# Nine more down products from high and low parts, other units for GpSimd's low parts and for the tanh gates, and all steps re-placed

## The diff under test

Three tables say per group which units have a native down product, whose low part GpSimd makes, and which gates are computed by Tanh. `NATIVE` goes from 105 to 96 entries, `TANH` from 53 to 48. `LOW_ON_POOL` goes from 95 to 107 entries; only those that are not in `NATIVE` make a low part, 64 before and 68 after, so of the 176 low parts GpSimd now makes 68 and VectorE 108. `FILL` (numbers of filler matmuls at twelve places of the opening) goes from 29 to 27 in sum. Nearly every slot tuple on the four engines has other numbers, by a few slots as a rule; the sizes, buffers, waits and operations stay.

```diff
 NATIVE = (
     (1, 9),
     (1, 12, 16),
-    (1, 2, 3, 5, 6, 9, 10, 11, 13, 15),
-    (1, 2, 3, 4, 7, 9, 10, 11, 12, 13, 14, 15),
-    (1, 3, 4, 5, 7, 9, 10, 11, 12, 13, 15),
+    (1, 2, 5, 6, 9, 10, 11, 12, 13),
+    (1, 2, 3, 4, 5, 7, 9, 10, 11, 12, 13, 14, 15),
+    (3, 4, 5, 7, 9, 10, 11, 12, 15, 16),
     (1, 4, 6, 7, 8, 9, 10, 11, 12, 13),
-    (1, 3, 5, 7, 9, 13, 15, 16),
-    (1, 3, 5, 7, 9, 13, 15),
+    (1, 3, 5, 7, 9, 15, 16),
+    (1, 5, 7, 9, 13, 15),
+    (1, 3, 5, 7, 9, 11, 16),
+    (1, 3, 5, 7, 9),
     (1, 3, 5, 7, 9, 11, 15, 16),
-    (1, 3, 5, 7, 9, 16),
-    (1, 3, 5, 7, 9, 11, 15, 16),
-    (1, 5, 7, 9, 11, 13, 15, 16),
+    (1, 7, 9, 11, 16),
     (1, 3, 7, 11, 13),
-    (3, 7, 16),
-    (9,),
-    (3, 11, 13),
+    (3, 7),
+    (3, 9),
+    (11, 13),
 )
 LOW_ON_POOL = (
-    (0, 1, 2, 4, 5, 6, 8, 9, 11, 14, 15),
-    (3, 7, 8, 9, 10, 11, 13, 14, 15),
-    (1, 9, 10, 14),
-    (4, 6, 9, 14),
-    (3, 6, 7, 9, 10, 14, 16),
-    (1, 5, 10, 12, 14),
-    (5, 6, 9, 10, 11, 15),
-    (0, 3, 6, 7, 8, 12),
-    (2, 6, 7, 10, 11, 12),
-    (0, 1, 4, 6, 7, 8, 10, 12),
-    (1, 9, 10, 12),
-    (3, 6),
-    (3, 12, 13, 14),
-    (1, 4, 7, 9, 12, 14, 16),
-    (0, 3, 4, 5, 13, 14, 15),
-    (1, 6, 7, 9, 13),
+    (0, 1, 2, 4, 5, 7, 8, 11, 14, 15),
+    (1, 2, 3, 7, 8, 9, 10, 11, 13, 14, 15),
+    (13, 14),
+    (2, 3, 5, 6, 7, 9, 10, 13),
+    (1, 6, 7, 9, 10, 11, 13, 14, 16),
+    (4, 5, 8, 9, 10, 12, 13, 14),
+    (2, 6, 10, 11, 15),
+    (0, 3, 6, 8, 12),
+    (6, 9, 10, 11, 12, 15),
+    (0, 1, 4, 6, 7, 8, 9, 12),
+    (7, 9, 10, 12, 15, 16),
+    (3, 6, 7, 9, 16),
+    (2, 12, 13, 14),
+    (1, 4, 6, 7, 9),
+    (0, 2, 3, 4, 5, 9, 11, 13, 14, 15, 16),
+    (6, 7, 9, 13),
 )
 HIDDEN = 5
 HALVES = 3
@@ -87,24 +87,24 @@
 
 TANH = (
     (0, 1, 4, 8, 11, 12, 13),
-    (11,),
+    (9,),
     (12, 13),
     (2, 8, 12, 13),
     (4, 6, 12, 13),
     (12, 13),
-    (3, 6, 7, 10, 15),
+    (6, 10, 12, 15),
     (8,),
-    (3, 4, 14, 15),
+    (3, 4, 15),
     (10, 15),
     (0, 2, 4, 9, 15),
-    (5, 16),
-    (4, 10, 11, 12),
-    (6, 8, 10, 16),
-    (0, 3, 12),
-    (0, 1, 8),
+    (5, 13, 16),
+    (10, 11, 12),
+    (5, 7, 16),
+    (3,),
+    (1, 8, 11),
 )
 
-FILL = (13, 2, 3, 3, 1, 1, 0, 5, 0, 0, 1, 0)
+FILL = (13, 4, 4, 0, 0, 0, 0, 6, 0, 0, 0, 0)
...
@@ GpSimd, prologue of the next group @@
-                if slot == (27, 25, 28, 17, 23, 19, 21, 27, 50, 27, 37, 26, 43, 25, 40, 38)[q]:
+                if slot == (26, 29, 40, 19, 19, 19, 20, 27, 42, 28, 41, 23, 47, 23, 53, 31)[q]:
                     pool.wait_ge(sig["r_xT"], q + 1)
@@ TensorE, attention and turning of a group's output @@
-                if slot == (2, 15, 22, 24, 30, 28, 30, 33)[n]:
+                if slot == (2, 12, 20, 20, 32, 28, 32, 35)[n]:
                     if n < 2:
                         keep_clock(FILL[3 + n])
...
-                    if slot == (22, 15, 25, 20, 16, 18, 22, 16, 19, 16, 17, 13, 16, 23, 16, 22)[g]:
+                    if slot == (22, 14, 13, 13, 16, 13, 20, 16, 15, 13, 13, 19, 20, 21, 14, 32)[g]:
                         out_turn(g, out_bank(it), it.pro)
```

More of the change, by code:

```diff
@@ L577, in weights_step @@
                 w1, w3 = w_stage[:, 0:PAIRS, :], w_stage[:, PAIRS:2 * PAIRS, :]
-                if slot == (12,)[0]:
+                if slot == (14,)[0]:
                     low_quarter(0, w1l, w1, w1h, 1)
-                if slot == (15,)[0]:
+                if slot == (21,)[0]:
                     low_quarter(0, w3l, w3, w3h, 2)
-                if slot == (27,)[0]:
[L583 to L588, removed]
+                if slot == (26,)[0]:
+                    low_quarter(1, w1l, w1, w1h, 1)
+                if slot == (23,)[0]:
+                    low_quarter(1, w3l, w3, w3h, 2)
+                if slot == (16,)[0]:
+                    low_quarter(2, w1l, w1, w1h, 1)
+                if slot == (27,)[0]:
                     low_quarter(2, w3l, w3, w3h, 2)
-                if slot == (12,)[0]:
+                if slot == (21,)[0]:
                     low_quarter(3, w1l, w1, w1h, 1)
-                if slot == (21,)[0]:
+                if slot == (33,)[0]:
                     low_quarter(3, w3l, w3, w3h, 2)
+                if slot == (38,)[0]:
+                    low_quarter(0, w2l, w2_stage, w2h, 3)
                 if slot == (34,)[0]:
-                    low_quarter(0, w2l, w2_stage, w2h, 3)
-                if slot == (36,)[0]:
                     low_quarter(1, w2l, w2_stage, w2h, 3)
-                if slot == (28,)[0]:
+                if slot == (34,)[0]:
                     low_quarter(2, w2l, w2_stage, w2h, 3)
-                if slot == (35,)[0]:
+                if slot == (34,)[0]:
                     low_quarter(3, w2l, w2_stage, w2h, 3)
@@ L630, in channel_step @@
             def channel_step(m, slot):
-                if slot == (39, 37, 42, 51, 37, 48, 49, 21)[m]:
+                if slot == (47, 38, 42, 52, 42, 43, 43, 18)[m]:
                     kept(pool, m)
@@ L634, in channel_step @@
                         .then_inc(sig["f_x"], 1)
-                if slot == (16, 16, 17, 19, 16, 15, 8, 17)[m]:
+                if slot == (16, 15, 15, 16, 17, 17, 6, 17)[m]:
                     rsqrt(a_rs[:, :], a_ve[:, :], "f_ve", m + 1, "f_rstd")
-                if slot == (21, 31, 21, 28, 22, 30, 17, 27)[m]:
+                if slot == (21, 30, 21, 29, 21, 30, 17, 26)[m]:
                     pool.wait_ge(sig["f_h"], m + 1)
@@ L692, in att_step @@
             def att_step(n, slot):
-                if slot == (0, 13, 13, 10, 24, 20, 20, 21)[n]:
+                if slot == (0, 11, 14, 9, 23, 18, 24, 23)[n]:
                     if n > 0:
@@ L702, in att_step @@
                     act.activation(a_xT[:, 0:S], pu[:, :], ACT.Copy).then_inc(sig["a_xT"], 1)
-                if slot == (0, 13, 22, 29, 30, 31, 34, 34)[n]:
+                if slot == (2, 13, 30, 19, 31, 29, 34, 35)[n]:
                     act.wait_ge(sig["a_gps"], n + 1)
                     act.activation(a_g[:, :], pv[:, :], ACT.Copy).then_inc(sig["a_g"], 1)
-                if slot == (7, 17, 30, 27, 34, 31, 35, 38)[n]:
+                if slot == (6, 15, 26, 22, 36, 32, 32, 36)[n]:
                     act.wait_ge(sig["a_vps"], n + 1)
                     act.activation(wide(a_v[:, :, :]), pu[:, :], ACT.Copy).then_inc(sig["a_v"], 1)
-                if slot == (1, 25, 32, 32, 35, 33, 36, 38)[n]:
+                if slot == (2, 27, 32, 30, 38, 33, 36, 37)[n]:
                     att_exp(n, 0, (0, 1), (0, P))
-                if slot == (3, 28, 38, 34, 36, 36, 38, 39)[n]:
+                if slot == (8, 32, 38, 33, 39, 36, 38, 39)[n]:
                     turn_probs(n, 0, 3)
-                if slot == (2, 35, 41, 36, 39, 39, 41, 39)[n]:
+                if slot == (2, 32, 41, 36, 39, 39, 39, 39)[n]:
                     att_exp(n, 1, (2,), (0,))
-                if slot == (7, 35, 42, 41, 42, 43, 43, 43)[n]:
+                if slot == (8, 33, 44, 41, 42, 41, 42, 42)[n]:
                     turn_probs(n, 1, 3)
-                if slot == (4, 37, 43, 43, 43, 43, 43, 43)[n]:
+                if slot == (6, 38, 44, 44, 44, 43, 42, 44)[n]:
                     att_exp(n, 2, (3,), (0,))
-                if slot == (13, 39, 47, 45, 46, 50, 47, 48)[n]:
+                if slot == (10, 39, 46, 48, 45, 47, 45, 53)[n]:
                     turn_probs(n, 2, 4)
@@ L761, in time_begin @@
             def time_begin(m, slot, q):
-                if slot == (11, 13, 15, 12, 11, 9, 11, 7)[m]:
+                if slot == (13, 13, 13, 12, 10, 9, 13, 8)[m]:
                     vectors_loaded()
@@ L807, in channel_step @@
                                    scale=vec[:, LN2_W:LN2_W + 1]).then_inc(sig["f_h"], 1)
-                if slot == (32, 40, 33, 41, 32, 41, 41, 38)[m]:
+                if slot == (31, 40, 34, 40, 32, 39, 39, 37)[m]:
                     relu_square(m, 0, pv)
-                if slot == (35, 41, 35, 41, 36, 38, 39, 41)[m]:
+                if slot == (35, 44, 36, 41, 36, 41, 44, 40)[m]:
                     act.wait_ge(sig["f_rec"], m + 1)
                     act.activation(f_tr, pu[:, :], ACT.Tanh, scale=0.5).then_inc(sig["f_tr2"], 1)
-                if slot == (35, 42, 36, 42, 33, 42, 43, 41)[m]:
+                if slot == (33, 44, 36, 43, 34, 43, 44, 41)[m]:
                     relu_square(m, 1, pv)
-                if slot == (41, 43, 43, 44, 42, 43, 45, 44)[m]:
+                if slot == (43, 44, 41, 44, 43, 43, 45, 45)[m]:
                     relu_square(m, 2, pu)
-                if slot == (44, 45, 44, 45, 43, 43, 46, 45)[m]:
+                if slot == (45, 47, 46, 45, 43, 46, 47, 46)[m]:
                     relu_square(m, 3, pv)
@@ L859, in first_step @@
             def first_step(slot):
-                if slot == (33,)[0]:
+                if slot == (28,)[0]:
                     unit(0, 0)
-                if slot == (36,)[0]:
+                if slot == (32,)[0]:
                     unit(0, 1)
```

(92 more changed lines are left out.)

126 lines of the change are left out of this document (63 added, 63 removed).

## What the kernel has to compute

```python
def swiglu(x, w1, w2, w3):
    return jax.nn.silu(x @ w1) * (x @ w3) @ w2
...
    scores = jax.nn.softmax(xf @ Wg, axis=-1)
    weights, indices = jax.lax.top_k(scores, TOP_K)
...
    for e in range(E):
...
        out = swiglu(xg, W1[e], W2[e], W3[e]) * w[:, None]
        y = y.at[tok].add(out)
    z = swiglu(xf, Ws1, Ws2, Ws3)
    return (y + z).reshape(B, S, D)
x = L0_attn_a_embeddings
x = x + _L0_attn_a_ref(_layernorm(x, axis=-1), ...)
x = x + _L0_ffn_ref(_layernorm(x, axis=-1), ...)
x = x + _L0_attn_b_ref(_layernorm(x, axis=-1), ...)
x = x + _L0_ffn_ref(_layernorm(x, axis=-1), ...)
```

## Where the time went without the edit

| what | value |
|---|---|
| median of three runs | 801.7 us (801.7 to 802.19) |
| profiled execution: its time, its span | 801.74 us, 800.0 us |
| TensorE (PE) busy | 791.5 us, 99% of the span |
| VectorE (DVE) busy | 629.6 us, 79% |
| ScalarE (ACT) busy | 555.8 us, 69% |
| GpSimd (POOL) busy | 617.1 us, 77% |
| units with a native down product, with a split one | 105, 167 |
| low parts by GpSimd, by VectorE (in the trace) | 64, 103 |
| mean granted TensorE clock | 1.0 |

### One profiled run, no edit

One profiled execution on the slowest core, in us unless ns is written; L12 is line 12 of the kernel. 1 busy time (PEld: TensorE's weight loads), 2 busy tenths in 40 slices (PEclk: granted clock), 3 DMA queues, 4 the chain that ended last, 5 costly groups with the idle time before them and its releaser, 6 DMA issues.

```text
span 800.0 us, 12594 instructions
## 1 busy us (share of the span) xinstructions
PE 791.5 (99%) x3779; PEld 603.8 (75%) x3779; DVE 629.6 (79%) x1516; ACT 555.8 (69%) x1016; POOL 617.1 (77%) x491
## 2 busy tenths in 40 slices
PE   8899999999999999999999999999999999999998
PEld 5687887777777776777778777887778778788785
DVE  5757755998897987987788887889689799766764
ACT  3577786867858777789675866759575765777553
POOL 7596878658758778688887878877886777968885
PEclk9999999999999999999999999999999999999999
DMA  9252525324244241452425424263452534524552
GB/s 323 68 137 49 127 53 135 80 69 109 56 106 119 57 120 52 109 133 57 118 57 131 108 64 112 56 156 95 109 120 59 116 67 109 119 66 97 124 133 63
DMA packets 49331, 80.73 MB, mean 101 GB/s; under 512 B 3280, under 2 KB 14544, under 8 KB 48880
## 3 DMA queue, kind: packets, MB, share of 16 engines
q1 hardware_dynamic: 48976, 79.72, 41.4%
q10 hardware_dynamic: 288, 0.20, 0.1%
HBM read 75.19 MB, written 4.72 MB: 100 GB/s over the span
## 4 chain that ended last, share of the span: by engine, by line
PE 97%; DVE 1%; ACT 1%; DMA 1%; issue 0%; POOL 0%; DVEq 0%; ACTq 0%
PE py L982 11%; PE pa L954 8%; PE pb L954 8%; PE pa L958 8%; PE pb L958 8%; PE pa L955 8%; PE pb L955 8%; PE py L987 5%; PE py L989 5%; PE py L988 5%; PE pu L1219 4%; PE pq L1176 2%; PE pu L1085 2%; PE pv L1061 2%; PE pu L1075 1%; PE pu L919 1%
## 5 line engine op out<-in xcount | busy, mean ns | idle before, releaser
L551 POOL TENSOR_TENSOR m_h<-m_v,m_wb 128x512 f32<-128x512 f32 x254 | 356.9, 1415 | 117.0 <-DVE m_v L1345 58.2
L687 ACT ACTIVATE m_th<-pa 128x512 f32<-128x512 f32 x219 | 129.5, 594 | 108.9 <-PE pa L958 107.9
L1345 DVE TENSOR_TENSOR m_v<-m_th,pb 128x512 f32<-128x512 f32 x205 | 138.8, 680 | 38.1 <-ACT m_th L687 21.3
L954 PE MATMUL pa<-m_xh,w1h 128*128 128x512 f32 x272 | 142.8, 525 | 0.0
L384 DVE TENSOR_TENSOR m_hl<-m_h,m_hh 128x512 fp32r<-128x512 f32 x103 | 90.4, 877 | 42.1 <-ACT m_hh L850 41.6
L954 PE MATMUL pb<-m_xh,w3h 128*128 128x512 f32 x272 | 116.1, 427 | 0.0
L850 ACT ACTIVATE m_hh<-m_h 128x512 fp32r<-128x512 f32 x167 | 104.5, 626 | 14.8 <-POOL m_h L551 12.6
L958 PE MATMUL pa<-m_xl,w1h 128*128 128x512 f32 x272 | 107.0, 393 | 0.0
L958 PE MATMUL pb<-m_xl,w3h 128*128 128x512 f32 x272 | 107.0, 393 | 0.0
L955 PE MATMUL pb<-m_xh,w3l 128*128 128x512 f32 x272 | 106.4, 391 | 0.0
L955 PE MATMUL pa<-m_xh,w1l 128*128 128x512 f32 x272 | 106.4, 391 | 0.0
(11 more groups left out here) (282 smaller groups left out, 1655.3 us busy)
## 6 DMA issues: line engine op xcount, KB each, us to landing
m_wb<-w_scratch SPq DMA_DIRECT2D x126, 512.0 KB, 6.5
x_sb<-in_x SPq DMA_DIRECT2D x8, 256.0 KB, 6.9
m_wb<-in_w SPq DMA_DIRECT2D x2, 1024.0 KB, 7.3
x_out<-x_sb SPq DMA_DIRECT2D x7, 256.0 KB, 6.5
u_scratch<-t_u SPq DMA_DIRECT2D x6, 256.0 KB, 2.1
t_u<-u_scratch SPq DMA_DIRECT2D x6, 256.0 KB, 2.8
f_kk<-in_w SPq DMA_DIRECT2D x1, 1024.0 KB, 10.0
w_scratch<-r_wT SPq DMA_DIRECT2D x16, 64.0 KB, 1.5
```

Source lines behind the costliest of these rows:

```text
L551: pool.tensor_tensor(hidden(g, p), gated(g, p), m_wb[:, p % (GRING * GP), :], ALU.mult).then_inc(sig["m_h"], 1)
L687: ins = act.activation(m_th[:, p % 2, :], pa[p % 2][:, :], ACT.Silu)
L954: pe.matmul(ps[:, :], high[:, p, :], xh, start=True, stop=False)
L1345: dve.tensor_tensor(gated(g, p), m_th[:, r, :], pb[r][:, :], ALU.mult).then_inc(sig["m_v"], 1)
```

## Timing with the edit

The kernel needs nearly the same time, 0.28% less.

The changed kernel takes 800.05 us (median of ten runs, 799.79 to 800.65) against 802.14 us for the kernel before (ten runs, 801.7 to 802.86). The ratio is 0.9972 with a 95% interval of 0.9964 to 0.9981: 2.1 us shorter, clear of noise.

A forecast was written before the change was run, and what follows sets the result against it. TensorE, busy for 791.5 of 800.0 us, was taken to bound the kernel. From 801.7 us, 1.6 us for nine down products gave 800.1, and a 0.2 us lean for the opening 799.9 us, between 797.4 and 802.6.

The forecast's parts named there:

- The price per unit: Down products on TensorE: each of nine units turned from native to split saves 0.18 us, 1.6 us in all.
- it lies on the path: The 1.6 us saved on nine down products counts in full, since all of it is TensorE's own time.
- The opening: Start of the kernel: two fewer fillers count nothing, re-placed steps zero with about 1.5 us spread; lean 0.2 us lower.
- keep a fifth of their time free or more, and off the path that costs nothing: ScalarE, GpSimd and VectorE: added work, such as 5.6 us on ScalarE and 5.3 us on GpSimd, adds no time.
- the re-placed steps can act mainly in the opening: Changed slots: most of TensorE's 8.5 us idle lies in opening and tail; the steady part has hardly any wait.
- The way named for the other side: Groups with nine or ten GpSimd low parts: late weightings stall TensorE, ending near 803.5 us; chance of slower 0.18.
- GpSimd was forecast to go from 617 to 622 us of busy time: GpSimd over the whole kernel: four more low parts at 1.33 us each add 5.3 us, reaching 78% busy.

## Review

### Why the prediction was right, and where its reasons were not

The main cause of the shorter time, as far as the traces show one, is TensorE's own time. In the steady part, between the first split down product and the last native one, it has gaps of 0.04 us in all in either kernel, and nine more down products that took 0.86 us each as native float32 products now take 0.69 us each as three float32r matmuls. The steady part shrank from 749.26 to 747.70 us, by 1.56 us. With nine units of the changed kernel made native again, and nothing else touched, it was 749.26 us once more; with 33 more native units in the kernel before it grew by 5.69 us, 0.172 us each. Not all of the timed gain of 2.1 us hangs on these units: with the nine native again the kernel took 801.08 us against 802.48 us for the kernel before on the same chip (ratio 0.9985, 0.9977 to 0.9994), so about 1.0 us was lost and 1.2 us stayed.

The Trainium skill says in "FP8 and Floating Point Precision", section TensorE Precision Notes, that a true FP32 product makes four passes through the array. The trace agrees roughly: the native product takes 0.86 us, 3.7 times the 0.23 us of one float32r matmul.

- The price per unit was forecast as 0.86 - 0.68 = 0.18 us, 1.6 us in all. It measured 0.173 us and 1.56 us. This step was right, and so was the claim that it lies on the path.
- The opening was left open, with a lean of 0.2 us. Its new slots and fillers are worth 0.27 us (37.81 us down to 37.54 us, counted from the first statistics). Another 0.54 us of the two spans' difference is only when the first load landed, which varies from 4.45 to 5.08 us over all traces whatever the opening. With the opening alone changed the timed ratio was 0.9996 (0.9987 to 1.0005).
- The tail was not in the sum, and takes 0.5 us back (4.48 us up to 4.98 us). TensorE reaches it 2.37 us earlier than before, GpSimd its last two weightings only 789.39 - 787.84 = 1.55 us earlier; the high part of unit 14 waits 0.61 us for GpSimd, and TensorE waits 0.28 us for that high part. With the nine units native again the tail was 4.51 us, with only the tables changed 5.06 us, and with only the slots changed 4.48 us, so it comes with the newly split units and not with the slots.
- The step that failed is this one: the other engines "keep a fifth of their time free or more, and off the path that costs nothing", together with "the re-placed steps can act mainly in the opening". With the three tables changed and every slot left as before, the kernel took 816.0 us, 13.6 us more than before at about the same busy shares (GpSimd 76%, VectorE 79%). With the slots changed and the tables left it took 811.1 us. With 33 native units less and the old slots it took 845.5 us, with GpSimd busy for 80% of the steady part. A mean share of 79% says nothing about the one place where an extra low part stands ahead of an operation that TensorE waits for: in the kernel with only the tables changed, one such place held TensorE up for 1.89 us, as VectorE reached the product of the last unit's activation with the bank pb too late. The slots were re-placed in the whole steady part so that the new tables fit, and that is what let the 1.56 us arrive: the changed kernel has the same tables as the one of 816.0 us.
- The way named for the other side, products that come late so that TensorE waits, is what happened in those kernels. It was seen as GpSimd's alone, whereas the largest share of TensorE's waits there ends with VectorE's products of activation and pb: 11.5 + 4.1 of 32.5 us in the kernel with 33 native units less, against 2.5 us for GpSimd's low parts. (Such a product can itself be held by a weighting of GpSimd, so GpSimd's share in it stays open.) The forecast of the time held since the slots had been fitted, which none of its rows showed: in that respect it was lucky.
- GpSimd was forecast to go from 617 to 622 us of busy time, by four low parts. These measured 5.2 us as forecast, but GpSimd came to 626.4 us; instructions that were there before make up the other 4.1 us.

The parts read from traces are 1.56 us in the steady part, 0.27 us in the opening and -0.50 us in the tail, 1.33 us in all. The medians differ by 2.1 us, with an interval of 0.7 us either way. The remaining 0.8 us is not explained. The traced execution of the kernel before lies 0.4 us under the median of its runs and that of the changed kernel 0.2 us under its own, and the landing of the first load moved by 0.5 us between the two. Which of the three tables fits its slots worst in a mixture was not tried either. Moving nine units back to native did not disturb the new slots, while putting back all three tables cost about 11 us against the changed kernel, so the misfit lies in the tables of GpSimd's low parts and of the tanh gates, or in the few native units in which the two kernels with 105 of them differ.

### What to carry to other kernels

Where one engine runs without a gap, the price of its work can be read as the step from start to start, and the sum held here to 0.01 us per unit. Whether it arrives is another question: ask for each new operation what it stands ahead of in its engine's order, and not how busy that engine is on average. When a table of assignments and the positions of the steps have been fitted to each other, they are one change: here either half alone cost 9 to 14 us, and both together gained 2.

### What the hardware showed that was not expected

VectorE's low part, a subtraction of two tiles in SBUF, took from 676 to 1783 ns in the kernel before for one and the same shape, while the product with pb, which reads one tile from a PSUM bank, never took over 691 ns. Durations of VectorE's instructions of both kinds in the kernel before (min/median/max in ns):

```profile
L384 DVE TENSOR_TENSOR m_hl<-m_h,m_hh x103: 676/693/1783, 47.3 to 794.1; 128x512 fp32r<-128x512 f32 x103
...
L1345 DVE TENSOR_TENSOR m_v<-m_th,pb x205: 627/681/691, 40.9 to 789.5; 128x512 f32<-128x512 f32 x103
```

With only the tables changed the median of the low part is higher as well:

```profile
L384 DVE TENSOR_TENSOR m_hl<-m_h,m_hh x108: 626/743/1818, 47.1 to 808.4; 128x512 fp32r<-128x512 f32 x108
```

The long ones lie beside GpSimd's work. In the eight traces of this case 272 of VectorE's low parts started while no GpSimd instruction ran, and none of them took more than 0.70 us; of the 542 that started while one ran, the median is 0.93 us and the longest 1.82 us. In the kernel with only the tables changed the low part of 1.80 us at 627.18 us ran while GpSimd added two tiles in SBUF:

```profile
625.92 1.28 POOL L551 TENSOR_TENSOR m_h<-m_v,m_wb 128x512 f32<-128x512 f32 x1 [1.22 <-DVE m_v L1345]
627.16 1.28 POOL L633 TENSOR_TENSOR x_sb<-x_sb,t_u 128x512 f32<-128x512 f32 x1
```

GpSimd started 0.02 us earlier, and 1.80 us is about GpSimd's 1.28 us and a part of VectorE's 0.69 us. In the kernel before, the low part at 615.72 us started 0.41 us before the same addition and took 1.00 us, and there GpSimd's addition is the longer one, 1.72 us and not 1.28:

```profile
616.13 1.72 POOL L633 TENSOR_TENSOR x_sb<-x_sb,t_u 128x512 f32<-128x512 f32 x1
```

The Trainium skill says in "SBUF — State Buffer", section Who interferes with whom, that a VectorE instruction with two SBUF inputs contends with a GpSimd instruction that reads SBUF, and that the order of issue decides which of the two is blocked. The trace agrees: 0.69 us against 1.80 us for VectorE where GpSimd came first, 1.28 us against 1.72 us for GpSimd where it came second, and no long case among the 205 products that read pb. No run here took GpSimd's work away from beside one low part with all else left alone, so the cause is argued and not shown. It suggests that a low part moved to GpSimd does not leave VectorE alone, which a sum of busy times can't show.

Entering a row of float32r matmuls has its own small price: after small matmuls or transposes the first float32r matmul takes 0.31 us to the next start (617.90 to 618.21 us in the kernel before, right after 32 matmuls of 128x128), and 0.23 us within a row (618.45 to 618.68 us).
